# Four-layer transformer block on one core: experts' second products by tokens, the norm on ScalarE, and the merged order as a string

## The chip, the cores and the metric

The kernel runs on one core of one Trainium2 chip. The metric is the device time of one execution in microseconds (us), the median of three runs. A profile is one more execution, whose span (from the first to the last instruction) and own time stand beside the runs.

## What is computed

The input `x` is 4 batch rows of 512 tokens by 128 features, in f32, with a context of 77 tokens per row and one conditioning vector per row. Four layers follow each other; their attentions have 16 heads of 8 features.

```
# layer 0: x += g * self_attn(rope(ln(x) mod))  with a block mask; x += g * cross_attn(...); x += g * mlp(...)
# layer 1, per token:
nx = ln(x) * gamma + beta
evidence = softmax(nx @ Wq @ (ctx @ Wk).T / sqrt(128)) @ (ctx @ Wv)
combined = concat(nx, evidence, anchor)
router_probs = softmax(combined @ router_W + router_b)            # 3 experts
h = silu(einsum('btc,ecr->bter', combined, e_w1) + e_b1)          # r = 256
expert_out = einsum('bter,erh->bteh', h, e_w2) + e_b2
routed = sum(expert_out * router_probs[..., None], axis=-2)
g = sigmoid(silu(combined @ gate_w1 + gate_b1) @ gate_w2 + gate_b2)
x = x + g * (routed @ out_w + out_b)
# layer 2: cross attention, ln modulated; layer 3: self attention, cross attention, mlp
```

Each batch row needs 8 layer norms: numbers 0 to 2 in layer 0, 3 in layer 1, 4 in layer 2, 5 to 7 in layer 3.

## The kernel before

**Steps and lanes.** The work is cut into some 1,840 steps, such as `ln_t` (transpose of the normed tile) or `exp` (one pair of score blocks and their exponential). The table `STEPS` names the engines that a step uses, in order: PE is TensorE, act is ScalarE, dve is VectorE, pool is GpSimd, sp is the queue that issues the DMAs. Each batch row is a lane with a chain of steps (`sequence`) and, for each attention core, four more streams: the maxima (`max`: scores on PE, row maxima on VectorE), their rows (`max_parts` on GpSimd, `max_t`, `max_rows` by DMA), the exponentials (`exp`: the scores again on PE, `Exp` on ScalarE) and the products with the values (`pv`, `pv_out`). Attentions 0 and 3 are self attentions with 32 pairs of 512 columns per row, attentions 1, 2 and 4 cross attentions with 8 pairs over 77 keys.

**One order for all.** `Order.merge` puts all streams into one list, `PLAN`: it asks a small model when each stream's next step could begin (`HOLDS` is the time per step and engine, `LINK` the time from one engine to the next) and takes the best by a key of weights (`EAGER`, `URGE`, `OWN`). Each engine then executes its steps in that list's order and waits by semaphore for counts of other engines. So every engine's queue, SP's and GpSimd's among them, is fixed beforehand, and a step that waits holds back all that stands behind it on its engine. While ordering, `run` also gives every PE step its bank of PSUM (7 banks, one more for `pv`) and, ahead of the first `pv`, fills gaps over 2 us with idle matmuls (`FILL`, L1743).

**The norm.** `ln_stats` (VectorE), `ln_rstd` (GpSimd, a power, L972), `ln_norm` (VectorE, four instructions of 128 x 128, L1289), then `ln_t` (four transposes on PE, L1516, and ScalarE's eviction with scale and bias, L1056).

**Layer 1's experts.** `expert_h` i makes one of six 128-row halves of the hidden layer, transposed (features on partitions, 512 tokens along the row): PE L1678 and L1679, ScalarE L1120. The probabilities lie by tokens; `probs_t` transposes them to 3 rows (L1692). `weigh` e multiplies a 3-row matrix `pick` by them, which spreads row e over all partitions (L1699), and VectorE multiplies both halves of the expert by the bank (L1407). `route` e multiplies the weighed halves by `w_e2o`, the experts' second matrices already multiplied by `out_w` (L1712); all three add up in one bank, which begins with the bias, a product of 3 rows (L1709). `routed` multiplies by the gate (L1413), and `l1_add` transposes the result (L1719) and adds it to x.

## Time and profile before

| | us |
|---|---|
| median of 3 runs | 919.29 (917.26 to 920.08) |
| the profiled execution's own time | 922.78 |
| its span | 920.6 |
| PE busy | 819.0 (89%) |
| VectorE busy | 639.9 (70%) |
| ScalarE busy | 507.6 (55%) |
| GpSimd busy | 178.7 (19%) |

### The profile page before, as it was taken

What the parts mean: (1) busy time and instruction counts of PE and PEld (TensorE: products, weight loads), DVE (VectorE), ACT (ScalarE), POOL (GpSimd) and SP (SyncE); (2) the same over time, 40 slices, a digit from 0 to 9 for tenths busy, and PEclk for the clock granted to TensorE, in tenths of its full rate; (3) what the DMA queues carried; (4) which work ended last, traced back from release to release, by engine and by line L of the source; (5) the groups of instructions that cost most, each with busy time, mean ns of one, the idle gap of its engine ahead of it and who ended that gap; (6) DMA issues with size and microseconds to landing.
All of it is one profiled execution on the core that took longest, in us unless ns stands there. A gap on an engine that the chain in (4) does not pass through costs nothing.

```text
span 920.6 us, 16312 instructions
## 1 busy us (share of the span) xinstructions
PE 819.0 (89%) x5802; PEld 336.4 (37%) x5802; DVE 639.9 (70%) x1661; ACT 507.6 (55%) x671; POOL 178.7 (19%) x444
## 2 busy tenths in 40 slices
PE   7878989997888998899999998998878999999788
PEld 7653323323223234444444434322332232323333
DVE  5868988996868855543453545689888888786532
ACT  0113655654546676673537363267566776876663
POOL 0312012012110222200030323122224021112300
PEclk7977999998989999999999898899999999999989
DMA  9153112212331302000020217014325041212301
GB/s 326 67 138 70 40 49 84 54 53 70 73 88 36 73 3 73 3 7 0 1 70 8 69 42 172 3 41 113 69 59 134 28 100 32 70 42 60 72 3 35
DMA packets 69603, 58.22 MB, mean 63 GB/s; under 512 B 23479, under 2 KB 66563, under 8 KB 69252
## 3 DMA queue, kind: packets, MB, share of 16 engines
q1 hardware_dynamic: 68200, 55.27, 23.5%
q10 hardware_dynamic: 1324, 1.92, 0.6%
q8 instruction: 47, 0.77, 0.4%
q14 instruction: 32, 0.26, 0.1%
HBM read 31.17 MB, written 24.49 MB: 60 GB/s over the span
## 4 chain that ended last, share of the span: by engine, by line
PE 60%; DVE 20%; ACT 7%; issue 5%; DMA 3%; SPq 1%; POOL 1%; ACTq 0%; DVEq 0%; POOLq 0%
PE pv_bank L1619 13%; DVE bank L1334 7%; PE bank L1562 5%; ACT pr L1085 5%; PE bank L1712 3%; PE bank L1678 3%; DVE mx L1337 3%; PE bank L1725 3%; PE bank L1599 3%; PE bank L1679 3%; PE bank L1730 3%; PE bank L1589 3%; PE bank L1531 2%; DVE mx L1339 2%; PE bank L1644 2%
## 5 line engine op out<-in xcount | busy, mean ns | idle before, releaser
L1085 ACT ACTIVATE pr<-bank 128x1024 f32<-128x1024 f32 (+1 forms) x352 | 340.6, 1023 | 119.6 <-PE bank L1594 78.3
L1334 DVE CUSTOM_DVE_ANT_0 bank<-bank,mask_q 128x512 f32<-128x512 f32 x256 | 169.1, 720 | 29.5 <-PE bank L1562 29.2
L1337 DVE TENSOR_REDUCE mx<-bank 128x2 f32<-128x1024 f32 x128 | 153.0, 1221 | 34.0 <-PE bank L1562 32.7
L1619 PE MATMUL pv_bank<-pr,va 128*32 128x512 f32 x1024 | 137.4, 614 | 0.0
L1562 PE MATMUL bank<-ks,qs 49*128 49x512 bf16 x512 | 96.3, 401 | 25.5 <-issue 8.0
L1339 DVE TENSOR_REDUCE mx<-bank 128x8 f32<-128x616 f32 x96 | 72.9, 793 | 28.0 <-PE bank L1568 27.7
L983 POOL CAST mp<-mx 128x16 bf16<-128x16 f32 x80 | 15.9, 199 | 351.1 <-DVE mx L1334 162.0
L1562 PEld LDWEIGHTS bank<-ks,qs 49*128 49x128 bf16 x512 | 23.6, 94 | 123.7 <-issue 49.3
L1589 PE MATMUL bank<-qs,ks 52*64 52x512 bf16 x512 | 55.2, 421 | 13.8 <-DMA qs<-mrow 8.2
L972 POOL TENSOR_TENSOR rstd<-var,eps_pow 128x4 f32<-128x4 f32 x32 | 32.4, 1014 | 170.1 <-DVE var L1281 169.8
L1362 DVE TENSOR_TENSOR x<-x,bank 128x512 f32<-128x512 f32 x28 | 19.3, 688 | 55.0 <-PE bank L1644 30.8
L1619 PE MATMUL pv_bank<-pr,vac 128*32 128x512 f32 x384 | 53.3, 632 | 0.9 <-ACT pr L1085 0.9
L1599 PE MATMUL bank<-qs,ks 52*128 52x512 bf16 x256 | 48.6, 391 | 5.3 <-ACT pr L1085 2.7
L1594 PE MATMUL bank<-mask_k,identb 64*64 64x512 bf16 x256 | 53.2, 405 | 0.0
L1594 PE MATMUL bank<-mask_s,identb 64*64 64x512 bf16 x256 | 52.3, 405 | 0.0
L1120 ACT ACTIVATE hid<-bank,anchors 128x512 f32<-128x512 f32 x24 | 16.5, 686 | 63.7 <-PE bank L1679 63.7
L1089 ACT ACTIVATE u<-pv_bank 128x512 f32<-128x512 f32 x40 | 23.9, 598 | 48.6 <-PE pv_bank L1619 48.6
L1289 DVE TENSOR_SCALAR xn<-x,mv,rstd 128x128 f32<-128x128 f32 x128 | 38.9, 379 | 11.9 <-POOL rstd L972 11.9
L1056 ACT ACTIVATE xt<-bank,affine 128x512 f32<-128x512 f32 x32 | 24.9, 778 | 38.3 <-PE bank L1516 38.3
L1601 PE MATMUL bank<-qs,ksc 52*77 52x512 bf16 x192 | 36.1, 409 | 7.8 <-ACT pr L1085 5.5
L1589 PEld LDWEIGHTS bank<-qs,ks 52*64 52x64 bf16 x512 | 15.1, 108 | 65.6 <-ACT pr L1085 26.0
L1348 DVE COPY mrow<-bank 48x128 bf16<-48x128 bf16 x80 | 16.7, 210 | 27.4 <-PE bank L1574 26.5
(224 smaller groups left out, 1272.7 us busy)
## 6 DMA issues: line engine op xcount, KB each, us to landing
qs<-q_parts SPq DMA_DIRECT2D x80, 192.0 KB, 4.3
q_parts<-xn SPq DMA_DIRECT2D x20, 384.0 KB, 2.6
ks<-k_parts SPq DMA_DIRECT2D x64, 96.0 KB, 2.7
q_parts<-xn SPq DMA_DIRECT2D x20, 256.0 KB, 2.2
k_parts<-u SPq DMA_DIRECT2D x8, 384.0 KB, 2.6
q_parts<-u SPq DMA_DIRECT2D x20, 128.0 KB, 2.1
qs<-mrow SPq DMA_DIRECT2D x160, 6.0 KB
late<-late_w SPq DMA_DIRECT2D x1, 2432.0 KB, 18.2
```

Of the source, the lines that this page charges most:

```text
L972: pool.tensor_tensor(rstd[s][:, :], var[s][:, :], eps_pow[:, 0:1].to_broadcast([P, TB]), ALU.pow).then_inc(pool_done, 1)
L1085: act.activation(pr[0:K, at:at + 2, :], pair(k)[0:K, :, :], ACT.Exp, scale=SCALE).then_inc(act_done, 1)
L1289: ins = dve.tensor_scalar(xn[s][:, t, :], x[s][:, t, :], mv[s][:, t, 0:1], rstd[s][:, t:t + 1], ALU.subtract, ALU.mult)
L1334: ins = dve.tensor_tensor_reduce(b[:, e, :], b[:, e, :], mask_q[:, qb, :], 1.0, -3e38, ALU.add, ALU.max, dst[:, e, g, qb:qb + 1])
L1337: dve.tensor_reduce(dst[:, :, g, qb], b[:, :, :], AX.X, ALU.max).then_inc(dve_done, 1)
L1339: dve.tensor_reduce(dst[:, :, :, 2 * p:2 * p + 2], b[:, :, 0:4 * NK].rearrange("p e (g t n) -> p e g t n", g=2, t=2), AX.X, ALU.max).then_ ...
L1562: ins = pe.matmul(b[:, e, :], qs[s][r:r + MROW, g, qb * P:(qb + 1) * P], ks[s][r:r + MROW, g, :], start=True, stop=True)
L1589: pe.matmul(b[HALF * c:HALF * (c + 1), e, :], ks[s][r:r + ROWS, g, kb * P + HALF * c:kb * P + HALF * (c + 1)], qs[s][r:r + ROWS, g, :], st ...
L1594: ins = pe.matmul(b[HALF * c:HALF * (c + 1), e, :], identb[r:r + HALF, r:r + HALF], m[r:r + HALF, kb, :], start=False, stop=True)
L1599: ins = pe.matmul(b[:, e, :], ks[s][r:r + ROWS, g, kb * P:(kb + 1) * P], qs[s][r:r + ROWS, g, :], start=True, stop=True)
L1601: ins = pe.matmul(b[0:NK, e, :], ksc[s][r:r + ROWS, g, :], qs[s][r:r + ROWS, g, :], start=True, stop=True)
L1619: ins = pe.matmul(b[32 * j:32 * j + 32, :], w, pr[:, n + j, :], start=(hg % 2 == 0 and kb == 0), stop=(hg % 2 == 1 and kb == last), skip_g ...
```

## The change

It has three parts.

**Experts.** `route` e takes the halves of the expert as ScalarE left them, as the stationary operand, in pieces of 128 tokens, and `w_e2o` as the moving one: 8 products of 128 columns where there were 2 of 512. The result has tokens on the partitions, so VectorE weighs it with the probability as a scalar per partition while it reads the bank, and adds it to a sum in `xn`: four instructions of 128 x 128 for each expert, from a bank of its own. The sum starts with the weighed biases, which a new GpSimd step, `expert_bias`, writes (five instructions of 128 x 512 in all). `probs_t`, `weigh`, the product of the biases and `routed` go. `l1_add` transposes the gate and not the result, and takes two instructions of VectorE for one.

**Norm.** `ln_norm` goes from VectorE to ScalarE: four activations with Identity, with scale and bias per token. The bias is minus mean times rstd, so `ln_rstd` has two more small instructions on GpSimd.

**Order.** `merge` no longer chooses. `MERGE` is a string of 1,827 letters; each names the stream whose next step comes (a to d the lanes' chains, e the tables of the setup, f to u the four streams of each lane's cores). Read by that rule, the new order loads ScalarE's function tables at 19 places where the order before has 17, and changes PE's row mode 790 times where it has 781; lanes and attentions follow each other in the order of before. The numbers in `HOLDS`, `LINK` and `LANDED` change too, and a model of the DMA queue is added; they now serve only to choose banks and fills.

```diff
-    "ln_stats": ("dve",), "ln_rstd": ("pool",), "ln_norm": ("dve",), "ln_t": ("pe", "act"),
+    "ln_stats": ("dve",), "ln_rstd": ("pool",), "ln_norm": ("act",), "ln_t": ("pe", "act"),
...
-    "router_probs": ("dve",), "probs_t": ("pe", "act"), "expert_h": ("pe", "act"), "weigh": ("pe", "dve"), "gate_h": ("pe", "act"),
-    "gate": ("pe", "act"), "route": ("pe",), "routed": ("dve",), "l1_add": ("pe", "dve"),
+    "router_probs": ("dve",), "expert_bias": ("pool",), "expert_h": ("pe", "act"), "gate_h": ("pe", "act"),
+    "gate": ("pe", "act"), "route": ("pe", "dve"), "l1_add": ("pe", "dve"),
...
-    experts = of(s, ("router",), ("router_exp",), ("gate_h",), ("router_probs",), ("expert_h", 0), ("probs_t",), ("expert_h", 1), ("weigh", 0),
-                 ("expert_h", 2), ("expert_h", 3), ("weigh", 1), ("route", 0), ("expert_h", 4), ("expert_h", 5), ("weigh", 2), ("route", 1),
-                 ("gate",), ("route", 2), ("routed",))
+    experts = of(s, ("router",), ("router_exp",), ("gate_h",), ("router_probs",), ("expert_bias",), ("expert_h", 0), ("expert_h", 1), ("expert_h", 2),
+                 ("route", 0), ("expert_h", 3), ("expert_h", 4), ("route", 1), ("expert_h", 5), ("gate",), ("route", 2))
...
+MERGE = ("acaaaeceaacacaaaceabaaaeaeeaaeaaacecccacbccceeeeccaeecebaggagggbccacgaaggaafggfcbggagfghhggfhaahaggfchigihgchgchgcgfigfd"
...
+        streams = [deque(items) for items in chains + [tables()]] + [deque() for _ in range(4 * LANES)]
+        for letter in MERGE:
+            n = ord(letter) - ord("a")
+            self.marks(streams, n, True)
+            item = streams[n].popleft()
             self.run(item)
...
-                dve.tensor_copy(pick[:, :, :], ident[0:E, 0:E].rearrange("p (e a) -> p e a", a=1).to_broadcast([E, E, P]))
...
-                    pool.tensor_tensor(rstd[s][:, :], var[s][:, :], eps_pow[:, 0:1].to_broadcast([P, TB]), ALU.pow).then_inc(pool_done, 1)
+                    pool.tensor_tensor(rstd[s][:, :], var[s][:, :], eps_pow[:, 0:1].to_broadcast([P, TB]), ALU.pow)
+                    link(pool, pool_link, n, pool.tensor_scalar(nm[s][:, :], mv[s][:, :, 0], -1.0, None, ALU.mult))
+                    pool.tensor_tensor(nmr[s][:, :], nm[s][:, :], rstd[s][:, :], ALU.mult).then_inc(pool_done, 1)
...
+                def expert_bias(k, s):
+
+                    pool.wait_ge(dve_done, count("dve", (s, "router_probs")))
+                    pool.wait_ge(act_done, count("act", (s, "l1_probs_t")))
+                    tmp = blocks(sum_t[s][:, :])
+                    for e in range(E):
+                        by_token = prob[s][:, :, e:e + 1].to_broadcast([P, TB, D])
+                        ins = pool.tensor_tensor(tmp if e else xn[s][:, :, :], e2b[:, e:e + 1, :].to_broadcast([P, TB, D]), by_token, ALU.mult)
+                        link(pool, pool_link, n, ins)
+                        if e:
+                            ins = pool.tensor_tensor(xn[s][:, :, :], xn[s][:, :, :], tmp, ALU.add)
+                            if e < E - 1:
+                                link(pool, pool_link, n, ins)
+                    ins.then_inc(pool_done, 1)
...
-                    pool.wait_ge(dve_done, count("dve", (s, "ln_norm", {2: 4, 3: 5, 4: 6}[m])))
+                    pool.wait_ge(act_done, count("act", (s, "ln_norm", {2: 4, 3: 5, 4: 6}[m])))
...
+                def ln_norm(k, s, m):
+                    act.wait_ge(pool_done, count("pool", (s, "ln_rstd", m)))
+                    reader = before_in_plan(k, s, "ln_t", "ctx_t", "attn_t", "route", "mlp_add")
+                    if reader:
+                        act.wait_ge(pe_done, count("pe", reader))
+                    for t in range(TB):
+                        ins = act.activation(xn[s][:, t, :], x[s][:, t, :], ACT.Identity, scale=rstd[s][:, t:t + 1], bias=nmr[s][:, t:t + 1])
+                    ins.then_inc(act_done, 1)
...
-                def probs_t(k, s):
-                    act.wait_ge(pe_done, count("pe", k))
-                    act.activation(prob_t[s][:, :], bank(k)[0:E, :], ACT.Identity).then_inc(act_done, 1)
...
-                def ln_norm(k, s, m):
-                    dve.wait_ge(pool_done, count("pool", (s, "ln_rstd", m)))
-                    reader = before_in_plan(k, s, "ln_t", "ctx_t", "attn_t", "route", "mlp_add")
-                    if reader:
-                        dve.wait_ge(pe_done, count("pe", reader))
-                    for t in range(TB):
-                        ins = dve.tensor_scalar(xn[s][:, t, :], x[s][:, t, :], mv[s][:, t, 0:1], rstd[s][:, t:t + 1], ALU.subtract, ALU.mult)
-                    ins.then_inc(dve_done, 1)
...
-                def weigh(k, s, e):
+                def route(k, s, e):
                     dve.wait_ge(pe_done, count("pe", k))
-                    dve.wait_ge(act_done, count("act", (s, "expert_h", 2 * e + 1)))
-                    for c in range(2):
-                        h = hid[s][:, 2 * e + c, :]
-                        ins = dve.tensor_tensor(h, h, bank(k)[:, :], ALU.mult)
+                    if e == 0:
+                        dve.wait_ge(pool_done, count("pool", (s, "expert_bias")))
+                    else:
+                        dve.wait_ge(dve_done, count("dve", (s, "route", e - 1)))
+                    b = blocks(bank(k)[:, :])
+                    for t in range(TB):
+                        ins = dve.scalar_tensor_tensor(xn[s][:, t, :], b[:, t, :], prob[s][:, t, e:e + 1], xn[s][:, t, :], ALU.mult, ALU.add)
                     ins.then_inc(dve_done, 1)
-                def routed(k, s):
-                    dve.wait_ge(pe_done, count("pe", (s, "route", E - 1)))
-                    dve.wait_ge(act_done, count("act", (s, "gate")))
-                    dve.scalar_tensor_tensor(ro[s][:, :], gt[s][:, :], 1.0, bank((s, "route", 0))[:, :], ALU.add, ALU.mult).then_inc(dve_done, 1)
-
                 def l1_add(k, s):
                     dve.wait_ge(pe_done, count("pe", k))
-                    dve.scalar_tensor_tensor(x[s][:, :, :], blocks(bank(k)[:, :]), 0.5, x[s][:, :, :], ALU.mult, ALU.add).then_inc(dve_done, 1)
+                    dve.wait_ge(dve_done, count("dve", (s, "route", E - 1)))
+                    do(dve.scalar_tensor_tensor(blocks(sum_t[s][:, :]), blocks(bank(k)[:, :]), 1.0, xn[s][:, :, :], ALU.add, ALU.mult))
+                    dve.scalar_tensor_tensor(x[s][:, :, :], blocks(sum_t[s][:, :]), 0.5, x[s][:, :, :], ALU.mult, ALU.add).then_inc(dve_done, 1)
...
-                        pe.matmul(b[0:E, 0:D], e_b2[:, :], w_out[:, :], start=True, stop=False)
-                        ins = pe.matmul(b[0:E, 0:D], ones[0:1, 0:E], rows[0:1, R_OUT, :], start=False, stop=True)
+                        for e in range(E):
+                            pe.matmul(b[:, e * D:(e + 1) * D], bvb[:, 3 + e, :], w_out[:, :], start=True, stop=False)
+                            ins = pe.matmul(b[:, e * D:(e + 1) * D], ones[0:1, :], rows[0:1, R_OUT, :], start=False, stop=True)
...
-                    pe.wait_ge(dve_done, count("dve", (s, "ln_norm", m)))
+                    pe.wait_ge(act_done, count("act", (s, "ln_norm", m)))
...
-                def probs_t(k, s):
-                    b = free_bank(pe, k)
-                    pe.wait_ge(dve_done, count("dve", (s, "router_probs")))
-                    for t in range(TB):
-                        ins = pe.transpose(b[0:E, t * P:(t + 1) * P], prob[s][:, t, :], ident[:, :])
-                    ins.then_inc(pe_done, 1)
-                def weigh(k, s, e):
-                    b = free_bank(pe, k)
-                    pe.wait_ge(act_done, count("act", (s, "probs_t")))
-                    pe.matmul(b[:, :], pick[:, e, :], prob_t[s][:, :], start=True, stop=True).then_inc(pe_done, 1)
                 def gate(k, s):
                     b = free_bank(pe, k)
                     pe.wait_ge(act_done, count("act", (s, "gate_h")))
                     pe.matmul(b[:, :], w_g2[:, :], gh[s][:, :], start=True, stop=True).then_inc(pe_done, 1)
                 def route(k, s, e):
-                    b = free_bank(pe, k) if e == 0 else bank((s, "route", 0))
-                    if e == 0:
-                        pe.matmul(b[:, :], e2b[:, :], prob_t[s][:, :], start=True, stop=False)
-                    pe.wait_ge(dve_done, count("dve", (s, "weigh", e)))
-                    for i in (2 * e, 2 * e + 1):
-                        ins = pe.matmul(b[:, :], w_e2o[:, i, :], hid[s][:, i, :], start=False, stop=(i == 2 * E - 1))
+                    b = free_bank(pe, k)
+                    pe.wait_ge(act_done, count("act", (s, "expert_h", 2 * e + 1)))
+                    for t in range(TB):
+                        for c in range(2):
+                            ins = pe.matmul(b[:, t * D:(t + 1) * D], hid[s][:, 2 * e + c, t * P:(t + 1) * P], w_e2o[:, 2 * e + c, :],
+                                            start=(c == 0), stop=(c == 1))
                     ins.then_inc(pe_done, 1)
                 def l1_add(k, s):
                     b = free_bank(pe, k)
-                    pe.wait_ge(dve_done, count("dve", (s, "routed")))
+                    pe.wait_ge(act_done, count("act", (s, "gate")))
                     for t in range(TB):
-                        ins = pe.transpose(b[:, t * P:(t + 1) * P], ro[s][:, t * P:(t + 1) * P], ident[:, :])
+                        ins = pe.transpose(b[:, t * P:(t + 1) * P], gt[s][:, t * P:(t + 1) * P], ident[:, :])
```

## Rows read from the trace of the kernel before

**Rows 1.** Busy time of each engine, clock and DMA by stretches of the span.

```profile
core 0: us, PE busy (x) PEld busy (x) DVE busy (x) ACT busy (x) POOL busy (x), PEclk, DMA share, GB/s
0.00:80.00 80.00, 62.29 (x359) 47.94 (x359) 58.16 (x202) 8.83 (x13) 14.16 (x21) 0.80 0.49 153
80.00:400.00 320.00, 284.77 (x2550) 102.92 (x2547) 246.58 (x766) 191.25 (x260) 56.25 (x159) 0.95 0.22 55
400.00:600.00 200.00, 190.78 (x888) 85.78 (x887) 98.21 (x265) 92.03 (x145) 37.44 (x81) 0.93 0.18 43
600.00:780.00 180.00, 158.74 (x1133) 53.06 (x1131) 158.38 (x260) 121.44 (x143) 43.47 (x105) 0.99 0.30 74
780.00:920.00 140.00, 122.37 (x882) 46.74 (x880) 78.58 (x172) 94.05 (x113) 27.37 (x78) 0.95 0.19 46
```

**Rows 2.** What TensorE's weight loads waited for, 600 to 780 us: total, times, longest.

```profile
PEld bank L1599 <- ACT pr L1085: 17.8, 30, 0.8
PEld bank L1562 <- DVE mx L1337: 9.4, 18, 1.0
```

**Rows 3.** Costliest groups of PE, each shape apart: count, busy us, mean ns.

```profile
L1712 PE MATMUL bank<-hid,w_e2o 128*128 128x512 f32 x48 | 29.8, 753 | 0.0
L1699 PE MATMUL bank<-xn,pick 3*128 3x512 f32 x24 | 13.4, 640 | 0.5 <-DVE mx L1339 0.4
L1692 PE MATMUL bank<-early,prob 128*3 128x128 f32 x16 | 2.9, 308 | 0.0
```

**Rows 4.** Timeline of PE in layer 1: start, us, engine, line.

```profile
423.62 1.12 PE L1699 MATMUL bank<-xn,pick 3*128 3x512 f32 x2
424.67 1.16 PE L1644 MATMUL bank<-g_co,xt 128*128 128x128 f32 x8
425.76 1.12 PE L1709 MATMUL bank<-xn,e2b 3*128 3x512 f32 x2
426.81 3.36 PE L1712 MATMUL bank<-hid,w_e2o 128*128 128x512 f32 x4
429.97 1.38 PE L1678 MATMUL bank<-xt,late 128*128 128x512 f32 x2
...
434.29 1.12 PE L1699 MATMUL bank<-xn,pick 3*128 3x512 f32 x2
435.34 1.98 PE L1712 MATMUL bank<-hid,w_e2o 128*128 128x512 f32 x4
437.17 1.02 PE L1704 MATMUL bank<-pg,late 128*128 128x512 f32 x2
```

**Rows 5.** Busy time and clock of four short stretches in layer 1.

```profile
427.00:431.00 4.00, 4.00 (x6) 1.65 (x6) 2.23 (x12) 0.00 (x0) 1.01 (x1) 0.57 0.00 0
475.00:479.00 4.00, 4.00 (x23) 1.65 (x22) 1.58 (x3) 0.00 (x0) 0.83 (x4) 0.57 0.00 0
522.00:530.00 8.00, 7.99 (x40) 3.25 (x33) 4.51 (x8) 0.00 (x0) 2.04 (x10) 0.57 0.00 1
580.00:588.00 8.00, 7.99 (x27) 2.89 (x21) 4.16 (x7) 0.00 (x0) 1.66 (x8) 0.57 0.02 3
```

**Rows 6.** Groups of VectorE and ScalarE, each shape apart.

```profile
L1289 DVE TENSOR_SCALAR xn<-x,mv,rstd 128x128 f32<-128x128 f32 x128 | 38.9, 379 | 11.9 <-POOL rstd L972 11.9
L1358 DVE TENSOR_TENSOR xn<-bank,rec 128x128 f32<-128x128 f32 x80 | 19.5, 286 | 1.4
L1035 ACT ACTIVATE vc<-bank 77x128 f32<-77x128 f32 x4 | 1.1, 270 | 0.0
L1020 ACT ACTIVATE pg<-bank,affine 128x77 f32<-128x77 f32 x4 | 1.7, 432 | 0.0
```

**Rows 7.** Busy time of L1289 (`ln_norm`) alone in two of the stretches.

```profile
80.00:400.00 320.00, 9.99 (x36) 0.95 0.22 55
...
600.00:780.00 180.00, 9.25 (x24) 0.99 0.30 74
```

**Rows 8.** Groups of GpSimd.

```profile
L972 POOL TENSOR_TENSOR rstd<-var,eps_pow 128x4 f32<-128x4 f32 x32 | 32.4, 1014 | 170.1 <-DVE var L1281 169.8
L1005 POOL TENSOR_TENSOR x<-x,bias_b 128x512 f32<-128x512 f32 x8 | 10.2, 1270 | 0.3
```

193 lines of the change are left out of this document (86 added, 107 removed), and 3 rows, old and new, of the table URGE.

## The prediction

> **What bounds the kernel now.** I read the busy time by stretches first [rows 1]. PE is the busiest engine everywhere, but not alone. From 400 to 600 us, where the rows are in layer 1 and its neighbours, PE is busy 190.78 of 200 us while VectorE has 98.21 and ScalarE 92.03: this stretch is as long as PE's work, and 9.2 us are idle. From 80 to 400 and from 600 to 780 us two engines are nearly full: PE leaves 35.2 and 21.3 us idle, VectorE is busy 246.58 of 320 and 158.38 of 180 us. There the end is set by how the queues interlock. In the last 140 us PE leaves 17.6 us idle and ScalarE is at 94.05. The waits of PE's weight loads say who holds it: from 600 to 780 us 17.8 us went to banks that `exp` had to free and 9.4 us to banks that `max` had to free [rows 2]. Then I went to the lines that the change touches, in the groups by shape [rows 3, 6, 8], and to the timeline of PE around them [rows 4].
>
> **Part 1, experts, on PE.** Removed: 12 `weigh` (24 records [rows 3]). One takes from 423.62 to 424.67 us, 1.05 us from start to start [rows 4]; 12 x 1.05 = 12.6 us. 4 bias products, 1.05 us each by 425.76 to 426.81 us [rows 4]: 4.2 us. 4 `probs_t` of four transposes, 16 records [rows 3]: eight products of 128 columns take 1.09 us from start to start (424.67 to 425.76 us [rows 4]), so four records about half, 0.5 us, 2.0 us in all. Sum 18.8 us off.
> Added: `route` in 16 records of 128 columns where it had 4 of 512. The old form at full clock takes 435.34 to 437.17 us, 1.83 us [rows 4]; the new one is the nearest to L1644 and at most 2 x 1.09 = 2.18 us. It streams the same columns, so it costs between 0 and 0.35 us more for each of 12: 0 to 4.2 us. I take 2.6 us, nearer to the upper bound since the only row of that form lies there. Net 16 us of PE work less, all of it in the stretch that PE fills; the transposes in `l1_add` stay, and the larger setup product is 4 more small matmuls, nothing beside what the rows resolve.
>
> **Part 1, the clock.** The four short stretches [rows 5] are full of PE work and yet stand at 0.57 of the clock, so most of each ran at 1.2 GHz instead of 2.4. (1 - 0.57) x 24 us = 10.3 us of work were lost in them. What they share is what came before: each begins inside or right behind the product of the biases, with a `weigh` shortly ahead of it. At 423.62 and 425.76 us stand two such matmuls of 3 rows, and the `route` behind them takes 3.16 us (426.81 to 429.97); at 434.29 us stands one alone, and the same `route` takes 1.83 us [rows 4]. PE was not idle before any of the four. The rows show the order of events, 3-row matmuls and then the fall, four times of four; I take it for cause and effect. The change takes every 3-row matmul of layer 1 away. The gain is between 0 (it was something else) and 10.3 us; I take 7, since the router's small products, which stay, stand near too, and the later halves of the two 8 us stretches follow cross-attention scores as well.
> TensorE: Matmul & The Clock Gate of the Trainium skill (section Why this matters for your kernels) says to avoid idle gaps of PE if the clock is to stay up. By it these four falls, which no gap precedes, would have no cause in the change, and the sum would lack these 7 us; it is the first rival.
>
> **Part 1, the other engines.** `route` on VectorE: 12 x 4 instructions of 128 x 128 out of a bank, nearest 0.286 us (L1358 [rows 6]), 1.15 us a step, in place of `weigh`'s two of 512. VectorE is half idle in that stretch [rows 1]: nothing. GpSimd gets `expert_bias`, five instructions of 128 x 512 at 1.27 us (L1005 [rows 8]) = 6.35 us, 25.4 us in all, into a stretch where it has 37.44 of 200 us busy [rows 1]. What is queued behind it is `max_parts` of the neighbour's cross attention, and in lane 3 the `bias` of lane 2 that its `max` waits for; VectorE's first `route`, and all behind it in VectorE's queue, waits too. The cover is three `expert_h` between it and `route` 0 and the other lanes' work on PE. I charge 2 us of lost cover (bounds 0 and 25.4). The gate is now due at `l1_add` only, so nothing is late there. ScalarE loses the eviction of `probs_t`, nothing beside its 92.03 of 200 us.
>
> **Part 2, the norm.** VectorE loses 38.9 us (128 at 379 ns [rows 6]), of which 9.99 us lie in 80 to 400 us and 9.25 us in 600 to 780 us, the stretches where it is nearly full [rows 7]. Those 19.2 us are worth something between 0 (PE and `exp` hold the stretch) and 19.2. Of 27.2 us of waits for banks 9.4 are VectorE's [rows 2], about a third; I take 6.
> ScalarE gains four activations per norm. The bounds are 0.27 us (L1035, a plain copy) and 0.432 us (L1020, with scale and bias per partition, 77 columns) [rows 6]: 1.1 to 1.7 us a norm, 35 to 55 us in all. ScalarE is busy 121.44 of 180 us in the late self attentions [rows 1], and `exp`, which stands behind each norm in its queue, is what PE waits for most [rows 2]. The norm also waits at the head of ScalarE's queue for `ln_rstd`, which is 1.014 us now (L972 [rows 8]) and gets two small instructions and a link. I charge 3 us for it (bounds 0, and the price in the last rival). From `ln_rstd` on the chain of one lane is some 0.4 us longer, hidden by the three other lanes.
> By ScalarE: Activation LUTs of the Trainium skill (section What ACT_TABLE_LOAD costs), 186 ns + 0.833 ns a column + 93 ns for each pointer operand less 93 ns of overlap, an estimate of 0.386 us an activation and 1.5 us a norm; the sum would stay the same.
>
> **Part 3, the order.** Every queue is reordered: PE, VectorE, ScalarE, and also SP, on which a step moved past a waiting one changes when all later DMAs go out. The lanes follow each other as before, mode changes of PE are nine more and table loads two more, so it is an order of the same kind with local moves. No row prices it. It acts on the idle time of PE outside the middle, 35.2 + 21.3 + 17.6 = 74 us [rows 1], and can add to it as well; the bounds are a third of it either way, 25 us less or more. I take 8 us less: steps no longer wait for VectorE's norms, and an order laid out for the new costs should use a tenth of that idle time.
>
> **Sum.** -16 - 7 + 2 - 6 + 3 - 8 = -32 us. The span of 920.6 us becomes 888.6, the profiled execution's own 922.8 becomes 890.8. It lies 3.5 us above the median of 919.3, so in terms of the median: 887 us.
>
> **Rivals.**
> - The clock falls for another reason and keeps falling (the rule above). For it: falls elsewhere follow gaps. Against it: four of four bias products are followed by one, the lone `weigh` at 434.29 us [rows 4] by none. 887 + 7 = 894 us. Chance 0.14.
> - The new order closes much of the idle time. For it: 74 us are there, and an order chosen letter by letter can place any step where a key of weights could not. Against it: the same skeleton, two full engines. If a third of it goes and not a tenth, 887 - 17 = 870 us. Chance 0.15.
> - The middle is no longer as long as PE's work: `expert_bias` holds back the maxima of the neighbour's cross attention. If half of 25.4 us shows, 887 - 2 + 13 = 898 us. For it: it stands ahead of `max_parts` in GpSimd's queue. Against it: GpSimd is a fifth busy, and PE has four lanes to choose from. Chance 0.13.
> - The other side: `ln_norm` in ScalarE's queue. Each of the 28 norms outside the setup stops the exponentials for its 1.1 to 1.7 us and for the wait for `ln_rstd`, up to 1.4 us; with 2.6 us passed to PE each, 28 x 2.6 = 73 us less the 3 charged, 957 us; with half of it passed on, 887 + 33 = 920 us. From 1.3 us a norm on it decides, for there the gain is gone. For it: `exp` is PE's largest wait. Against it: PE's waits for `exp` are many and short (30 of at most 0.8 us), and ScalarE has a third of its time free. Taken between the two, about 930 us. Chance 0.07.
>
> **How the numbers follow.** The forecast, 887 us, has 0.51, with a range of its own of 877 to 897. Two in ten may be left out: below it the wide gain of the order beyond 868 us, above it the slower rival and the tail of the third. That gives 868 to 910 us. A change of under 0.3% (916.5 to 922.0 us) could not be told from none. Faster: all but the last rival and a small tail of the third, 0.89; within 0.3%: 0.04; slower: 0.07.
>
> **What would show it.** Between layer 1's first router and its last `l1_add`, no 4 us stretch full of PE work below the full clock (right), or falls as many as before (first rival). `route` at 1.8 to 2.2 us on PE. The stretch from 400 us on shorter by 20 us or more, still with PE over 93% busy. `ln_norm` on ScalarE at 0.27 to 0.43 us an instruction, and PE's waits for `exp` not above those of before; if they double, the last rival has it. VectorE busy some 40 us less. PE's idle time outside the middle at 60 to 70 us: under 50 the order gave more than I take, over 80 it took. Wrong would be the whole if PE's idle time in the middle rose above 20 us, for the removed work would then be only waits in another place.

## The result: 821 us, far below the forecast range

| | us |
|---|---|
| the kernel before, on the same chip, median | 919.68 (917.26 to 924.17) |
| the changed kernel, median | 821.35 (820.78 to 824.44) |
| ratio | 0.8933, 95% interval 0.8892 to 0.8974 |
| forecast | 887 (868 to 910) |

The direction was right. The gain was 98 us where 32 were forecast, so the prediction was wrong by its size.

The first lines of the page after, to be held against the table of the profile before (920.6 us, PE 819.0):

```profile
span 818.9 us, 16442 instructions
## 1 busy us (share of the span) xinstructions
PE 765.7 (93%) x5816; PEld 327.3 (40%) x5816; DVE 600.3 (73%) x1559; ACT 559.8 (68%) x797; POOL 214.3 (26%) x528
```

PE is busy 53.3 us less, and its idle time fell from 920.6 - 819.0 = 101.6 us to 818.9 - 765.7 = 53.2 us. The stretches below answer to [rows 1]. They are cut where PE has executed as many records as before at 80, 400, 600 and 780 us, with the idle matmuls and the lines that the change touches left out of the count.

```profile
core 0: us, PE busy (x) PEld busy (x) DVE busy (x) ACT busy (x) POOL busy (x), PEclk, DMA share, GB/s
0.00:72.00 72.00, 56.95 (x278) 42.57 (x279) 51.02 (x177) 14.48 (x34) 16.92 (x31) 0.79 0.65 191
72.00:359.00 287.00, 273.65 (x2546) 94.50 (x2546) 240.02 (x744) 205.44 (x283) 58.15 (x173) 0.98 0.23 56
359.00:531.00 172.00, 166.27 (x996) 93.00 (x996) 91.33 (x255) 105.50 (x184) 63.15 (x115) 0.98 0.20 50
531.00:689.00 158.00, 149.24 (x1118) 50.49 (x1117) 144.94 (x235) 133.81 (x167) 46.56 (x121) 1.00 0.33 82
689.00:818.90 129.90, 119.55 (x882) 46.77 (x882) 73.01 (x152) 100.55 (x132) 29.49 (x88) 0.97 0.20 52
```

Three things stand in the rows. Of the 101.7 us that the span lost, 28 lie in the middle, where the experts' work is; 8 lie in the setup and 33, 22 and 11 in the stretches around, which the experts do not touch. PE leaves 13.4 and 8.8 us idle in the stretches of self attention, where it left 35.2 and 21.3. And PEclk is 0.97 or more from 72 us on, where it was 0.93 to 0.99 from 80 us on.

Clock and idle time can be put into one account. The span is PE's idle time, plus what the lower clock costs ((1 - mean clock) x span, an estimate that takes PE as busy while the clock is down), plus the idle matmuls (L806 and L1743, `FILL` among them), plus the rest, the work at full clock. For the kernel before: 101.6, (1 - 0.942) x 920.6 = 53.4, 22.2, and 743.4 us. For the changed kernel: 53.2, 28.7, 11.1, and 725.9 us. So of 101.7 us off the span 48.4 are idle time, 24.7 clock, 11.1 fills and only 17.5 work. This is one execution of each kernel: the four executions of the changed kernel had mean clocks of 0.956 to 0.965, which moves its clock term between 28.7 and 36.2 us.

The groups of the changed lines, which answer to [rows 3, 6, 8]:

```profile
L1696 PE MATMUL bank<-w_e2o,hid 128*128 128x128 f32 x192 | 24.0, 278 | 0.0
L1059 ACT ACTIVATE xn<-x,nmr,rstd 128x128 f32<-128x128 f32 x128 | 52.5, 485 | 8.5 <-POOL nmr L958 7.9 <-PE bank L1715 0.6
L1407 DVE SCALAR_TENSOR_TENSOR xn<-bank,prob,xn 128x128 f32<-128x128 f32 x48 | 13.5, 343 | 25.2 <-PE bank L1696 13.9 <-POOL xn L990 11.3
L957 POOL TENSOR_SCALAR nm<-mv 128x4 f32<-128x4 f32 x32 | 7.5, 233 | 0.0
L958 POOL TENSOR_TENSOR nmr<-nm,rstd 128x4 f32<-128x4 f32 x32 | 6.4, 201 | 2.7
```

and PE around one `route`, in the timeline:

```profile
390.28 1.02 PE L1689 MATMUL bank<-pg,late 128*128 128x512 f32 x2
391.14 1.95 PE L1696 MATMUL bank<-w_e2o,hid 128*128 128x128 f32 x16
392.92 1.88 PE L1710 MATMUL bank<-xt,late 128*128 128x512 f32 x4
```

The new `route` takes 1.78 us from start to start; the old one took 1.83 at full clock and 3.16 in the fall behind the bias product [rows 4].

Two short stretches of the middle are full of PE work and still below the full clock:

```profile
368.00:372.00 4.00, 4.00 (x25) 1.45 (x24) 1.58 (x12) 2.14 (x10) 2.54 (x5) 0.60 0.00 0
484.00:488.00 4.00, 4.00 (x17) 1.53 (x17) 0.67 (x3) 2.33 (x3) 2.60 (x6) 0.61 0.53 197
```

The second follows 2.02 us in which PE waited. The first follows no wait: ahead of it, from 367.00 to 368.88 us, stand the router's products of 3 columns in the lane that reaches layer 1 first. The other three lanes' routers are followed by no fall.

### The profile page after: what moved, and what is told of

Read it like the earlier page. It is cut to its first block, busy times and chain, and to the rows that moved or that the text cites. A ratio compares the mean times of both kernels' runs of the same rounds, so it can differ in the third digit from the quotient of the medians.

```text
span 818.9 us, 16442 instructions
## 1 busy us (share of the span) xinstructions
PE 765.7 (93%) x5816; PEld 327.3 (40%) x5816; DVE 600.3 (73%) x1559; ACT 559.8 (68%) x797; POOL 214.3 (26%) x528
## 4 chain that ended last, share of the span: by engine, by line
PE 69%; DVE 14%; ACT 6%; issue 4%; DMA 3%; POOL 1%; SPq 0%; ACTq 0%; DVEq 0%; POOLq 0%
PE pv_bank L1617 17%; PE bank L1560 7%; DVE bank L1331 5%; PE bank L1587 4%; PE bank L1715 3%; PE bank L1597 3%; ACT pr L1095 3%; PE bank L1710 3%; PE bank L1676 3%; PE bank L1677 3%; DVE mx L1334 3%; PE bank L1529 3%; PE bank L1592 3%; PE bank L1696 3%; PE bank L1642 2%
## 5 line engine op out<-in xcount | busy, mean ns | idle before, releaser
L1095 ACT ACTIVATE pr<-bank 128x1024 f32<-128x1024 f32 (+1 forms) x352 | 345.1, 1022 | 80.7 <-PE bank L1592 54.8
L1560 PE MATMUL bank<-ks,qs 49*128 49x512 bf16 x512 | 96.7, 393 | 11.1 <-DVE mx L1331 4.0
L956 POOL TENSOR_TENSOR rstd<-var,eps_pow 128x4 f32<-128x4 f32 x32 | 33.2, 1038 | 145.6 <-DVE var L1287 145.6
L1059 ACT ACTIVATE xn<-x,nmr,rstd 128x128 f32<-128x128 f32 x128 | 52.5, 485 | 8.5 <-POOL nmr L958 7.9
L1587 PE MATMUL bank<-qs,ks 52*64 52x512 bf16 x512 | 53.1, 404 | 5.1 <-DVE mx L1331 2.9
L1592 PE MATMUL bank<-mask_k,identb 64*64 64x512 bf16 x256 | 51.0, 387 | 0.0
L1592 PE MATMUL bank<-mask_s,identb 64*64 64x512 bf16 x256 | 50.0, 387 | 0.0
L977 POOL CAST xn<-hid 128x512 bf16<-128x512 f32 x20 | 12.2, 611 | 111.1 <-DVE hid L1319 78.1
L1617 PEld LDWEIGHTS pv_bank<-pr,va 128*32 128x32 f32 x1024 | 20.5, 108 | 39.5 <-issue 33.8
L1331 DVE DVE_READ_ACCUMULATOR2_ANT mx<- 128x1 f32 x256 | 35.7, 139 | 0.0
```

What stands on the lines that cost most here:

```text
L956: pool.tensor_tensor(rstd[s][:, :], var[s][:, :], eps_pow[:, 0:1].to_broadcast([P, TB]), ALU.pow)
L1059: ins = act.activation(xn[s][:, t, :], x[s][:, t, :], ACT.Identity, scale=rstd[s][:, t:t + 1], bias=nmr[s][:, t:t + 1])
L1095: act.activation(pr[0:K, at:at + 2, :], pair(k)[0:K, :, :], ACT.Exp, scale=SCALE).then_inc(act_done, 1)
L1331: ins = dve.tensor_tensor_reduce(b[:, e, :], b[:, e, :], mask_q[:, qb, :], 1.0, -3e38, ALU.add, ALU.max, dst[:, e, g, qb:qb + 1])
L1560: ins = pe.matmul(b[:, e, :], qs[s][r:r + MROW, g, qb * P:(qb + 1) * P], ks[s][r:r + MROW, g, :], start=True, stop=True)
L1587: pe.matmul(b[HALF * c:HALF * (c + 1), e, :], ks[s][r:r + ROWS, g, kb * P + HALF * c:kb * P + HALF * (c + 1)], qs[s][r:r + ROWS, g, :], st ...
```

## The experiments

Each kernel was timed beside the kernel before; ratios are to that kernel, with 95% intervals. In the diffs, "one line of the string" stands for the string from three letters ahead of the first place where it differs.

**The parts against the order.** The code of before, of the parts and of the orders was put together in all ways. The order of before is used as a string of its own letters, with the steps that a part removes left out; the string of the change gets the old experts' steps set between its own.

```diff
# order_only: experts and norm of before, string and cost numbers of the change
-    "ln_norm": ("act",) ... expert_bias ... route ("pe", "dve")
+    "ln_norm": ("dve",) ... probs_t, weigh, route ("pe",), routed
# one line of the string, two chain steps put in
-acacaaccadcaaacaaccbadbccccbccacddaacdaddcdaddda
+acaacaaccaadcaaaacaaaccbadbccccbccacddaacdaddcda
```

> The kernel before with its own experts and its norm on VectorE, but its steps in the order of the string and with the new cost numbers for banks and fills. Theory A (the order is what the prediction missed, and works by itself): 98 us came off where the parts were priced at 24, so about 65 us of it are the order's, 850 to 865 us. Theory B (order and parts only work together, since the string was laid out for a VectorE without norms): at most 20 us, 900 us or more.

867.71 us, ratio 0.9429 (0.937 to 0.9488). The order alone takes 5.7% off the old parts, close to theory A. Its account: 68.7 us idle, 39.8 clock, 16.7 fills, 740.4 work, from these lines.

```profile
span 865.6 us, 16213 instructions
## 1 busy us (share of the span) xinstructions
PE 796.9 (92%) x5750; PEld 326.8 (38%) x5750; DVE 637.4 (74%) x1661; ACT 516.0 (60%) x673; POOL 177.9 (21%) x444
```

```diff
# parts_old_order: experts and norm of the change, the list of before as the string
-            ("expert_h", 2), ("route", 0), ("expert_h", 3), ("expert_h", 4), ("route", 1), ("expert_h", 5), ("gate",), ...
+            ("expert_h", 2), ("expert_h", 3), ("route", 0), ("expert_h", 4), ("expert_h", 5), ("route", 1), ("gate",), ...
```

> The new experts and the norm on ScalarE, in the order of before (steps that went are left out, expert_bias stands behind router_probs) and with the old cost numbers. Theory A: what the prediction priced for the parts, 24 us off, 890 to 900 us. Theory B: the same or less. Theory C (the parts were priced too low and the order is worth little): 850 us or less.

959.35 us, ratio 1.0425 (1.036 to 1.049): slower than before, against all three theories. So the order's share is larger than the whole gain, and the parts need it. The two parts were then tried apart.

```diff
# norm_old_order, all_but_experts: only the norm's hunks; in the order of before, in the string
+                        ins = act.activation(xn[s][:, t, :], x[s][:, t, :], ACT.Identity, scale=rstd[s][:, t:t + 1], bias=nmr[s][:, t:t + 1])
# experts_old_order, all_but_norm: only the experts' hunks; in the order of before, in the string
+                        ins = dve.scalar_tensor_tensor(xn[s][:, t, :], b[:, t, :], prob[s][:, t, e:e + 1], xn[s][:, t, :], ALU.mult, ALU.add)
```

> Of the change only the norm on ScalarE; the order, the experts and the cost numbers of before. Both parts together in the old order cost 37 us (ratio 1.0425 to before). Theory D (the norm in ScalarE's old queue does it, as the prediction's last rival had it: PE waits for the norm right ahead of ln_t): 45 to 60 us slower than before, PE's waits for xn from ScalarE 25 us or more. Theory E (the experts do it, through expert_bias or the banks of route): within 15 us of before.

> Of the change only the experts; the order, the norm and the cost numbers of before. Theory D: the prediction's price holds, 16 us of PE work and 10 us of clock, 15 to 28 us faster than before. Theory E: slower than before.

> The string and the new experts, the norm left on VectorE. If the norm on ScalarE is worth its place in the new order (VectorE is nearly full in the self attentions): 10 to 25 us slower than the changed kernel's 821. If it only costs: equal or faster.

> The string and the norm on ScalarE, the experts as before with their steps set into the string. PE has 16 us more work and the 3-row matmuls are back: 20 to 35 us slower than the changed kernel's 821 by either theory; beyond 40 us the string would be laid out for the new experts so closely that the comparison says little of them.

| ratio to before | no part | experts | norm | both |
|---|---|---|---|---|
| order of before | 1 | 0.9969 (0.9933 to 1.0005), 916.25 us | 1.0534 (1.0473 to 1.0596), 967.81 us | 1.0425, 959.35 us |
| the string | 0.9429, 867.71 us | 0.9185 (0.9132 to 0.9238), 842.46 us | 0.931 (0.926 to 0.936), 855.39 us | 0.8933, 821.35 us |

In the string the experts take 25 us off the old norm and 34 off the new one, and the norm takes 12 off the old experts and 21 off the new ones. In the order of before the experts alone can't be told from nothing (the interval holds 1; theory D had foreseen 15 to 28 us), they take 8 us off the new norm, and the norm adds 49 us to the old experts and 43 to the new ones. What becomes of the experts' saved work there is to be seen in the middle of experts_old_order, cut at the same work as [rows 1]:

```profile
400.00:590.00 190.00, 167.82 (x975) 92.62 (x972) 100.80 (x283) 90.22 (x141) 59.89 (x101) 0.96 0.18 45
```

PE is idle 22.2 us there, where it was idle 9.2. Over the whole span the account says 743.4 - 726.1 = 17.3 us less work and 115.1 - 101.6 = 13.5 us more idle time. PE's two longest waits in that stretch, 3.5 and 2.8 us, stand beside `expert_bias` on GpSimd. The first:

```profile
464.27 1.04 POOL L1001 TENSOR_TENSOR u<-e2b,prob 128x512 f32<-128x512 f32 x1
465.39 1.26 POOL L1004 TENSOR_TENSOR xn<-xn,u 128x512 f32<-128x512 f32 x1
466.61 1.02 POOL L972 TENSOR_TENSOR rstd<-var,eps_pow 128x4 f32<-128x4 f32 x1
467.66 1.11 DVE L1300 TENSOR_SCALAR xn<-x,mv,rstd 128x128 f32<-128x128 f32 x4 [9.67 <-POOL rstd L972]
468.69 2.91 DVE L1350 TENSOR_REDUCE mx<-bank 128x8 f32<-128x616 f32 x4
469.54 0.44 PE L1580 MATMUL bank<-ksc,qs 49*128 49x77 bf16 x8 [3.51 <-DVE mx L1350]
```

GpSimd is busy with `expert_bias` from 460.68 to 466.65 us, and the `rstd` of another lane stands behind it. VectorE waits 9.67 us for that `rstd`, the row maxima stand behind the norm on VectorE, and PE stands idle 3.51 us for the maxima; from 470 to 476 us PEclk is 0.50 to 0.54. Ahead of the second wait the `rstd` came in time, but the four norm instructions on VectorE took 4.64 us (508.15 to 512.79) beside `expert_bias` (508.08 to 514.06), where they took 1.11 us at 467.66:

```profile
508.15 4.64 DVE L1300 TENSOR_SCALAR xn<-x,mv,rstd 128x128 f32<-128x128 f32 x4 [0.97 <-POOL rstd L972]
512.94 0.63 PE L1528 MATMUL bank<-early,xn 128*128 128x128 f32 x4 [2.82 <-DVE xn L1300]
```

So these two waits, 6.3 of the 13 us of new idle time, come with the place of `expert_bias` in the old order. For the first the lines show the chain; that GpSimd slowed VectorE in the second was not tested by itself.

Where the norm on ScalarE costs in the order of before, it is also PE's longest wait. Of norm_old_order:

```profile
PE bank L1519 <- ACT xn L1061: 26.2, 16, 3.3
```

Of parts_old_order:

```profile
PE bank L1531 <- ACT xn L1076: 29.0, 17, 3.3
```

And of the changed kernel:

```profile
PE bank L1514 <- ACT xn L1059: 2.1, 3, 1.2
```

The columns are the wait in total, how often, and the longest. L1519, L1531 and L1514 are the transposes of `ln_t`. The wait for the norm, 26 to 29 us in the old order, is 2.1 us in the string. That the wait is the price is not shown by this; parts_old_norm_early below speaks against it.

**Banks and fills.** The string with its banks and fills chosen by the old numbers:

```diff
-LINK = {"pe": .215, "act": .2, "dve": .18, "pool": .11, "sp": .05}
+LINK = {"pe": .35, "act": .22, "dve": .2, "pool": .15, "sp": 0.}
# and HOLDS, TILE, LANDED and the landing of a DMA as before
```

> The changed kernel with the string, but its PSUM banks and fills chosen with the old cost numbers. If the banks matter: over 10 us slower than the changed kernel. If the order of steps alone does it: within 5 us of it, 816 to 826 us.

828.92 us, ratio 0.9008 (0.8952 to 0.9064), against 0.8933 (0.8892 to 0.8974). The intervals overlap; it lies between the two cases foreseen. Banks and fills together are worth some 8 us by the medians, and by the intervals no more than 16, not the order's share. The old numbers also leave no idle matmul in PE's gaps, and PEclk in the first 80 us is 0.65 where the changed kernel has 0.76 in the same 80 us, some 9 us of clock; so these 8 us may be the fills' and not the banks'.

**The clock.** The old kernel with 128 rows where 3 were:

```diff
-        g2h = sb("g2h", [P, 1]); e2b = sb("e2b", [E, D]); pick = sb("pick", [E, E, P])
+        g2h = sb("g2h", [P, 1]); e2b = sb("e2b", [P, D]); pick = sb("pick", [P, E, P])
...
-                    pe.matmul(b[:, :], pick[:, e, :], prob_t[s][:, :], start=True, stop=True).then_inc(pe_done, 1)
+                    pe.matmul(b[:, :], pick[:, e, :], yt[s][:, :], start=True, stop=True).then_inc(pe_done, 1)
```

> The kernel before; the matmuls of weigh and of the bias take 128 rows (125 of them zero in the stationary operand) where they took 3. Same columns, same order. Theory of the prediction (the 3-row matmuls bring the clock down): the four falls behind the bias products vanish from the clock, and 5 to 10 us from the time. Rival: the falls stay and the time stays within 2 us.

910.21 us, ratio 0.9879 (0.9847 to 0.9911): 11 us faster by full rows alone. (`yt` holds the transposed probabilities in its first 3 rows; the other rows of `pick` and `e2b` are zero.) In 400 to 600 us, held against [rows 1]:

```profile
400.00:600.00 200.00, 187.69 (x976) 87.67 (x977) 111.57 (x283) 102.33 (x158) 39.00 (x89) 1.00 0.18 43
```

PEclk is 1.00 where it was 0.93. The timeline of the same place as [rows 4]:

```profile
426.34 1.02 PE L1701 MATMUL bank<-xn,pick 128*128 128x512 f32 x2
427.38 1.13 PE L1646 MATMUL bank<-g_co,xt 128*128 128x128 f32 x8
428.34 1.02 PE L1711 MATMUL bank<-xn,e2b 128*128 128x512 f32 x2
429.20 1.88 PE L1714 MATMUL bank<-hid,w_e2o 128*128 128x512 f32 x4
430.92 1.02 PE L1680 MATMUL bank<-xt,late 128*128 128x512 f32 x2
```

The `route` behind the bias product takes 1.72 us from start to start (429.20 to 430.92), not 3.16. The bias product itself takes 0.86 us, not 1.05: the 3-row form was also slower at full clock. Between the two profiles lie 13.1 us, by the account 8.0 of clock and 5.5 of work. A fifth fall of the kernel before, which begins behind 2.86 us of idle PE at 564 us, is gone here too, so not all of the clock need be the 3-row matmuls'.

**Distances in the order.** Counting the PE steps that stand between a step's feeder and the step showed the string to be looser: in the median 5 and not 3 from `ln_norm` to `ln_t`, 5 and not 1 from `pv_out` to `heads_t`, 3 and not 2 from `max_parts` to `max_t`. Theory S was that these distances are its worth. Eight kernels went to it. The first two draw steps of the changed kernel up.

```diff
# after_tight (all six kinds; attn_t and attn_out end up no nearer) and after_tight_ln (ln_t alone): one line of the string
-aaeceaacacaaaceabaaaeaeeaaeaaacecccacbccceeeecca
+aaeaceacacacaaeabaaaeaeeaaeaaacecccacbccceeeecca
```

> The changed kernel, its order altered in one way: each heads_t, attn_t, attn_out, max_t, ln_t and mlp_add on PE is drawn up to stand at most one or two PE steps behind the step that makes its input, as in the order of before (median 1 to 3 steps there, 3 to 5 in the string). Theory S (the string is faster since PE's steps stand farther behind what they wait for): 30 to 60 us slower than 821, PE's idle time over 85 us. Rival M (it is faster through the mix of lanes and kinds): within 12 us of 821.

978.86 us, ratio 1.0675 (1.0612 to 1.0738): 158 us over the changed kernel, where theory S foresaw 30 to 60.

> As the last, but only ln_t is drawn up behind its norm. Theory S: the norm on ScalarE stands behind exponentials, so PE waits for it: 8 to 25 us slower than 821, with 15 us or more of PE's waits on xn from ScalarE. Rival: within 5 us.

891.19 us, ratio 0.9646 (0.9557 to 0.9734): 70 us for one kind of step, far over what theory S had foreseen. PE's wait for the norm there:

```profile
PE bank L1515 <- ACT xn L1060: 35.6, 24, 2.9
```

35.6 us of waits against 2.1: about half of the 70 us. The next two push steps back in the order of before.

```diff
# parts_old_ln_spaced, and old_spaced: one line of the string each
-aacaaaacaaaccaaaabaeadebeaeacdceaaacaaabcceeggcc
+aaccbedebeedebeeeeeaaaaaaaccaaaaaaaaccaaacaaaccg
-aacaaaacaaaccaaaabaeadebeaeacdceaaacaaabcceeggcc
+aaccbedebeedebeeaaaaaaaccaaaaaaaaccaaacaaaccggcc
```

> The new experts and norm in the order of before (959 us so), with ln_t pushed back on PE until 8 PE steps stand between it and its norm where there were 3 in the median; all else keeps the old order as far as it can. Theory S: 20 us or more of the loss come back, 920 to 940 us. Rival (the loss is ScalarE's time, not PE's wait): 950 us or more.

1034.27 us, ratio 1.1281 (1.1204 to 1.1357).

> The kernel before, parts and cost numbers as before, its order altered by one rule: PE steps stand 3 to 5 PE steps behind what they wait for (heads_t and ln_t 5, max_t and the others 3, pv 4). Theory S: a third to two thirds of the 54 us that the string gave this kernel, 885 to 905 us. Rival M: within 8 us of before, or slower.

1049.31 us, ratio 1.1416 (1.1351 to 1.1481). Both are slower than everything else, against theory S. The rule did more than set distances: old_spaced loads ScalarE's tables at 25 places where before has 17. Its PE idle time is 1047.4 - 871.6 = 175.8 us:

```profile
span 1047.4 us, 16511 instructions
## 1 busy us (share of the span) xinstructions
PE 871.6 (83%) x5884; PEld 363.0 (35%) x5884; DVE 640.7 (61%) x1661; ACT 520.2 (50%) x680; POOL 178.4 (17%) x444
```

So greater distance by such a rule is no cure. The next kernels ask the same of the old parts in the string, of ScalarE's queue, and of the stages.

```diff
# order_only_old_gaps and order_only_tight_ln: the string of order_only, one line each
-aaeceaacacaaaceabaaaeaeeaaeaaacecccacbccceeeecca
+aaeaceacaccaaaeabaaaeaeeaaeaaacecccacbccceeeecca
-aaeceaacacaaaceabaaaeaeeaaeaaacecccacbccceeeecca
+aaeaceacacacaaeabaaaeaeeaaeaaacecccacbccceeeecca
```

> The parts of before in the string's order (868 us, against 920 in the old order), but each heads_t, attn_t, attn_out, max_t, ln_t and mlp_add drawn up so far that it stands no more PE steps behind the step that feeds it than it did in the order of before. Theory S (the string's whole worth is these distances): 905 us or more, PE idle over 95 us. Theory S2 (half of it): 885 to 905. Rival M (the distances are worth nothing with these parts): 868 to 875.

970.15 us, ratio 1.0566 (1.0517 to 1.0615). This is over the 905 us that theory S asked for. But with distances no greater than those of before the string is 50 us slower than the order that has such distances by itself. The string's worth can't be taken apart into them.

> The same base, only ln_t drawn up one PE step behind its norm, as in after_tight_ln (70 us there), but here the norm is VectorE's. If the distance costs through ScalarE's queue: under 35 us, 875 to 903 us. If it costs the same on either engine: 930 us or more.

927.13 us, ratio 1.0097 (1.0051 to 1.0142): 59 us over order_only, where the same edit cost 70 us with the norm on ScalarE. The price is mostly that of the moved `ln_t` on either engine; ScalarE's queue makes it larger by some 10 us at most.

```diff
# new_then_old_layer0: the string to the end of layer 0's self attentions, then the order of before
-ohdhjhjdkjhjdikkjidjiljoljjadjlalmjdnadmdmallaol
+ohdjjjkjkjjdjhadhjdkhidijdjdilajlldalmadmaomllba
```

> The parts of before; the string's order up to the end of the last self attention of layer 0 (where order_only is 26 us ahead of before), and what is left in the order of before. If the string's gain is local and adds up stage by stage: 885 to 900 us. If it hangs on the whole order: 910 us or more.

913.85 us, ratio 0.9957 (0.9936 to 0.9979). The last self attention of layer 0 ends at 307.0 us in its profile, 30.5 us ahead of before (337.5 us), and the kernel ends 7.6 us ahead in its profile, 4 us by the ratio. The first two lines are of new_then_old_layer0, the last two of before:

```profile
0.00:307.00 307.00, 280.67 (x2464) 117.56 (x2464) 265.95 (x846) 161.30 (x215) 54.45 (x133) 0.93 0.33 92
307.00:913.00 606.00, 533.75 (x3288) 212.30 (x3286) 371.90 (x816) 356.42 (x462) 123.30 (x311) 0.95 0.21 50
0.00:337.50 337.50, 292.52 (x2506) 126.33 (x2506) 268.58 (x849) 157.76 (x213) 56.19 (x137) 0.91 0.31 83
337.50:920.00 582.50, 526.45 (x3300) 210.12 (x3296) 371.34 (x813) 349.84 (x458) 122.50 (x307) 0.96 0.21 52
```

The lead was no work put off: without the idle matmuls (108 and 160 records) PE had executed 2,356 records by 307.0 us and 2,346 by 337.5. It was lost behind that place, where the mixed kernel takes 23 us longer for the same work and leaves PE idle 72.3 us where before leaves 56.1. Its list is not quite the old one there: 62 of 1,239 steps stand elsewhere, and it loads tables at 23 places in all and not 17, at 1.283 us each. Why the old list runs worse behind the string is not shown.

```diff
# parts_old_norm_early: each ln_norm right behind its ln_rstd; one line of the string
-aacaaaacaaaccaaaabaeadebeaeacdceaaacaaabcceeggcc
+aaccaaaaaaaccaaaabaeadebbeaeacddceaaacaaacceeggc
```

> Both parts in the order of before (959 us), with each ln_norm right behind its ln_rstd in the order, so ahead of one to three exponentials (more in a few) in ScalarE's queue. If the exponentials ahead of the norm are what PE waits for: 15 us or more come back, 945 us or less. If ScalarE then waits for GpSimd instead and holds the exponentials: 955 us or more.

957.44 us, ratio 1.0421 (1.0369 to 1.0473): no change from 959.35. This was the direct repair by the first reading of PE's wait. The wait did go, and the time stayed:

```profile
PE bank L1531 <- ACT xn L1076: 8.1, 5, 2.6
ACT xn L1076 <- POOL nmr L975: 48.2, 20, 13.2
```

PE's wait for the norm fell from 29.0 to 8.1 us, but PE's idle time only from 143.0 to 139.9: ScalarE, with the norm at the head of its queue, now waits 48.2 us for GpSimd where it waited 22.2. The second of the two cases foreseen is what happened. It also took `ln_t` from 3 to 6 PE steps behind its norm in the median, with no gain.

The last two are a control, one random shake, and a middle value.

```diff
# after_jitter: every step's place shaken by up to 3; after_ln_three: ln_t at most 3 steps behind
-aaeceaacacaaaceabaaaeaeeaaeaaacecccacbccceeeecca
+aaeacaeaaccacabeaaaeaaeeaaaeaaccecccabccceeeeacc
-aaggaafggfcbggagfghhggfhaahaggfchigihgchgchgcgfi
+aagbgaafggfcggagfghhggfhaahaggfchigihgchgchgcgfi
```

> The control for the runs that drew steps up: the changed kernel, the steps of its order shaken at random by up to 3 places (0.7 on the mean, over half of them move), distances to the feeding steps on the mean as they were. If a step right behind its feeder is what costs: under 20 us more than the changed kernel's 821. If the order is so finely fitted that any disturbance costs: 850 us or more, and the runs that drew steps up say little about distance.

928.98 us, ratio 1.013 (1.009 to 1.017). A shake of 0.7 places on the mean costs 108 us, more than the whole change brought. It is no perfect control: it loads tables at 23 places where the string has 19, at 1.283 us each. No single wait carries the rest; the longest in total is 14.1 us, of the products with the values for their exponentials.

```profile
span 929.3 us, 16517 instructions
## 1 busy us (share of the span) xinstructions
PE 805.0 (87%) x5842; PEld 343.2 (37%) x5842; DVE 602.5 (65%) x1559; ACT 568.5 (61%) x801; POOL 213.4 (23%) x528
```

> The changed kernel with ln_t at most 3 PE steps behind its norm (as in the median of the old order, 5 in the string, 1 in after_tight_ln); 23 of 32 places move. Theory S: between the changed kernel's 821 and the 891 of after_tight_ln, 835 to 865 us. If only being directly behind costs: within 10 us of 821.

852.2 us, ratio 0.9277 (0.9231 to 0.9323): 31 us for 23 moved transposes, between the two ends as theory S had it; PE's wait for the norm is 9.8 us. But the control takes the ground from under it: a random shake that leaves the mean distances as they were costs more than the 70 us of after_tight_ln. Theory S is not shown. What is shown is that the string bears no small moves: every one that was tried, of the 23 or more `ln_t` or of over half of all steps by at most 3 places, cost 31 us or more. The order of before was not shaken so; of it the runs show that it bears neither the new norm nor the distances that were forced on it.

**The account over all kernels.** In us, from each profile's span, PE busy time, mean clock and idle matmuls:

| kernel | span | PE idle | clock | fills | work |
|---|---|---|---|---|---|
| changed | 818.9 | 53.2 | 28.7 | 11.1 | 725.9 |
| all_old_model | 826.4 | 55.9 | 43.0 | 7.0 | 720.5 |
| all_but_norm | 846.2 | 67.3 | 38.9 | 18.0 | 722.0 |
| after_ln_three | 852.3 | 71.5 | 43.5 | 9.9 | 727.4 |
| all_but_experts | 855.3 | 58.5 | 42.8 | 10.0 | 744.0 |
| order_only | 865.6 | 68.7 | 39.8 | 16.7 | 740.4 |
| after_tight_ln | 890.2 | 95.9 | 53.4 | 16.2 | 724.7 |
| before_128_rows | 907.5 | 102.0 | 45.4 | 22.2 | 737.9 |
| new_then_old_layer0 | 913.0 | 98.6 | 53.0 | 16.8 | 744.6 |
| experts_old_order | 914.6 | 115.1 | 50.3 | 23.1 | 726.1 |
| before | 920.6 | 101.6 | 53.4 | 22.2 | 743.4 |
| order_only_tight_ln | 921.5 | 102.3 | 54.4 | 23.9 | 740.9 |
| after_jitter | 929.3 | 124.3 | 64.1 | 15.2 | 725.7 |
| parts_old_norm_early | 956.1 | 139.9 | 67.9 | 24.4 | 723.9 |
| parts_old_order | 959.9 | 143.0 | 64.3 | 24.6 | 728.0 |
| norm_old_order | 965.3 | 126.4 | 74.3 | 23.5 | 741.1 |
| order_only_old_gaps | 972.9 | 133.5 | 76.9 | 26.2 | 736.3 |
| after_tight | 975.9 | 157.8 | 73.2 | 20.6 | 724.3 |
| parts_old_ln_spaced | 1029.3 | 182.6 | 105.0 | 29.6 | 712.1 |
| old_spaced | 1047.4 | 175.8 | 112.1 | 33.2 | 726.3 |

The work of the new experts is 720 to 728 us in these orders, of the old ones 736 to 745; only the two slowest fall out, at 712 and 726. The clock term, an estimate, charges the lower clock over PE's idle time too, and these two have most of it. All the rest is idle time and what goes with it: between the changed kernel and after_tight 104.6 us more idle time come with 44.5 us more clock term, 0.43 us for each us of idle time, for the same reason rather too much than too little.

## Why the prediction was wrong, step by step

- **PE's work, -16 us: right, with `route` a little too dear.** The account gives -17.5 us. `route` is 1.78 us, inside the bounds of 1.83 to 2.18 but for 0.05; I had taken 0.2 us more for it than before. With full rows most of the 3-row matmuls come to 0.86 us, so about 0.2 us of each was their form (one, ahead of products of 128 columns, still takes 1.04: 426.34 to 427.38).
- **The clock, -7 us of at most 10.3: right in mechanism.** before_128_rows shows it: 11 us (0.9879), of which some 8 are clock, with no fall left from 400 to 600 us. TensorE: Matmul & The Clock Gate of the Trainium skill (section Why this matters for your kernels) looks to idle gaps; falls without a gap are what this case's rows show beside it. By the rule alone the four falls would have stayed; here the measurement decides.
- **`expert_bias`, +2 us, and the third rival.** In the changed kernel PE idles 5.7 us in the middle, 3.5 less than before, so nothing of its 25.4 us shows. In experts_old_order the rival came true, by another way than the one named: not through `max_parts`, but through a norm's `rstd` that stood behind `expert_bias` on GpSimd, and through norm instructions on VectorE that took longer beside it. PE's idle time in the middle is 22.2 us there, over the 20 us that the prediction named as the sign of being wrong.
- **The norm, -6 and +3 us: the size was not its own to have.** In the string the norm is worth 12 to 21 us, in the old order it costs 43 to 49. The last rival had put the whole change at 920 to 957 us; parts_old_order came to 959.35. That PE's wait for the norm (26.2 us) is the price is not shown: parts_old_norm_early took most of the wait away, and ScalarE's wait for GpSimd, the rival's other half, took its place. The rival did not come true in the changed kernel because the order changed too. My price of an instruction was 0.27 to 0.432 us; measured 0.485 each, and 0.41 of busy time with overlap. By ScalarE: Activation LUTs of the Trainium skill (section What ACT_TABLE_LOAD costs) one takes 186 + 107 + 2 x 93 = 479 ns, an estimate that the trace's 485 bears out; with the overlap of 93 ns taken off, as in the prediction, it is 0.386 us, beside the trace's 0.41.
- **The order, -8 us, bounds 25 either way: this step failed.** The prediction put it so: "an order of the same kind with local moves. No row prices it", and "an order laid out for the new costs should use a tenth of that idle time". Measured it is -52 us with the old parts (0.9429) and -138 us from parts_old_order to the changed kernel. The moves were not local. Of the 1,843 steps that order_only shares with before, 1,749 stand at another place in the list, 9.8 places away on the mean. And nine more mode changes were counted over two different sets of steps; with the same steps, in order_only, they are 809 against 781. Neither count tells an order's worth: after_jitter keeps the order of lanes and attentions, has 8 mode changes less than the string and 4 table loads more, and loses 108 us. A third of 74 us as the bound was a guess with no ground, and it left out the clock and the fills, which went down by 24.7 and 11.1 us in this pair (a part of the clock by the experts, as above).
- **The order inside the other steps.** The sum took parts and order as terms that add. They don't: the experts take 3 us that can't be told from none, or 34, and the norm costs 49 or gains 21, according to the order they stand in. To price a part by the rows of before and leave the order alone would have missed the sign: my terms for the parts alone, 24 us off, became 39 us on.
- **The rivals.** The second, the order closing much of the idle time, had the right mechanism at 870 us with a chance of 0.15. It was priced at a third of the idle time outside the middle. Measured: 35.2 + 21.3 + 17.6 = 74.1 us before, 13.4 + 8.8 + 10.4 = 32.5 us after. Half of that gone, with the clock on top, would have been nearer.
- **The signs to look for.** No stretch of 4 us full of PE work below the full clock in layer 1: missed, two are there, at 368 and 484 us, though none behind a `route`; the prediction had taken 7 of its 10.3 us in part for the router's small products, and one of the two stands behind those. The middle shorter by 20 us or more with PE over 93% busy: seen, 28 us and 97%. `ln_norm` at 0.27 to 0.43 us: missed, 0.485. VectorE 39.6 us less busy: seen. "Under 50 the order gave more than I take": 32.5, so the sign itself told it.

What stays open is which moves in the string are worth what. The distances from feeder to step are a candidate that after_ln_three fits and that order_only_old_gaps and after_jitter do not isolate; a simple rule for distances made it worse twice. DMA queue order and the balance of exponentials were not tried alone.
